# Mask matmuls issued in pairs behind even units, and base points added between expert weighings

## The diff under test

Within the last feed-forward's loop over units, TensorE issues the hidden products of unit u first, and behind units 0, 2 and 4 the masks of the two units u + 2 and u + 3. In the first feed-forward, VectorE's two additions to the base points are made after the weighings of units 3 and 5 and no longer ahead of unit 0.

```diff
             for u in range(E):
-                if u + 2 < E:
+                chosen_hidden(u)
+                if u % 2 == 0 and u + 2 < E:
                     expert_masks(u + 2)
-                chosen_hidden(u)
+                    expert_masks(u + 3)
                 if u == 0:
                     transposes(5, lambda j: xn[:, j, :, :], "xn", 3, [1], m=P)
...
-            dve.wait_ge(sem("pidx"), 3)
-            for c0, col in ((0, 1), (J * GP1, 2)):
-                vw = base1[:, c0:c0 + J * GP1]
+
+            def base_points(col):
+
+                dve.wait_ge(sem("pidx"), 3)
+                vw = base1[:, (col - 1) * J * GP1:col * J * GP1]
                 step(v.tensor_scalar(vw, vw, pf[:, col:col + 1], None, ALU.add))
...
                 v.tensor_tensor(hid, hid, bank(6 + u % 2, 0, F0, [1, 512]), ALU.mult).then_inc(sem("hw"), 1)
+                if u in (3, 5):
+                    base_points(1 if u == 3 else 2)
```

## The program it belongs to

```python
# first feed-forward: top-2 of 8 experts, all experts computed and weighed
h = jax.nn.gelu(xf @ w1 + bb1, approximate=False)
y = h @ w2 + bb2
acc + we[:, None] * y
...
# second convolution: where to sample
loc = grid + kg + off
lx = jnp.clip(loc[..., 0], 0.0, W - 1.0)
...
# last feed-forward: one expert per token (argmax), capacity C
buf = jnp.zeros((E, C, D), dtype=h.dtype).at[idx, pos_safe].set(x, mode='drop')
hmid = jax.nn.relu(jnp.einsum('ecd,edf->ecf', buf, w1) + b1[:, None, :])
ybuf = jnp.einsum('ecf,efd->ecd', hmid, w2) + b2[:, None, :]
```

## Where the time went without the edit

| | us |
|---|---|
| median of three runs | 274.34 |
| the profiled execution | 273.77 |
| its span | 272.0 |
| TensorE busy | 230.9 (85%) |
| VectorE busy | 191.2 (70%) |
| chain that ended last, share of TensorE / VectorE | 39% / 30% |
| two gate matmuls (L848) back to back, at 105.83 us | 0.60 |
| VectorE idle before the fifth / seventh weighing (L1425) | 1.13 / 1.32 |
| TensorE busy from 240.00 to 250.00 | 10.00 |

### Its profile

One profiled execution on the slowest core, in us unless ns is written; L12 is line 12 of the kernel. 1 busy time (PEld: TensorE's weight loads), 2 busy tenths in 40 slices (PEclk: granted clock), 3 DMA queues, 4 the chain that ended last, 5 costly groups with the idle time before them and its releaser, 6 DMA issues.

```text
span 272.0 us, 3157 instructions
## 1 busy us (share of the span) xinstructions
PE 230.9 (85%) x1006; PEld 131.3 (48%) x1011; DVE 191.2 (70%) x480; ACT 60.2 (22%) x102; POOL 136.6 (50%) x195
## 2 busy tenths in 40 slices
PE   0999988987999979979798777789899988999980
PEld 0736467863345623224524233557577856434430
DVE  7797889997894886473506799898877138425486
ACT  1221953210001282614114000101001212311000
POOL 5400009885990619712600899999997002000760
PEclk9999999999999889999999999999999999999996
DMA  3526991000000000000059000000000000000000
GB/s 93 173 69 147 208 227 70 0 2 0 2 0 1 2 1 1 0 0 2 0 123 202 2 4 0 0 2 0 2 0 0 0 2 1 0 2 0 0 19 19
DMA packets 5760, 9.39 MB, mean 35 GB/s; under 512 B 2390, under 2 KB 2926, under 8 KB 5742
## 3 DMA queue, kind: packets, MB, share of 16 engines
q1 hardware_dynamic: 5742, 9.18, 14.5%
HBM read 7.48 MB, written 1.69 MB: 34 GB/s over the span
## 4 chain that ended last, share of the span: by engine, by line
PE 39%; DVE 30%; POOL 16%; issue 7%; ACT 6%; DMA 1%; DVEq 1%; ACTq 0%; POOLq 0%
POOL ring L265 13%; PE ps L1058 5%; PE ps L960 4%; PE ps L810 4%; DVE ps L1225 3%; PE ps L928 3%; PE ps L792 3%; PE ps L986 2%; DVE cm L1172 2%; DVE ring L289 2%; PE ps L725 2%; PE ps L862 2%; POOL big L554 2%; PE ps L840 2%; PE ps L978 1%
## 5 line engine op out<-in xcount | busy, mean ns | idle before, releaser
L265 POOL TENSOR_TENSOR ring<-big 128x384 f32<-128x384 f32 x72 | 57.7, 850 | 16.9 <-DMA big<-pad 16.5
L299 POOL TENSOR_TENSOR big<-big 128x512 f32<-128x512 f32 x30 | 31.9, 1092 | 34.7 <-DMA big<-pad 30.0
L960 PE MATMUL ps<-ring,ident 128*128 128x384 f32 x100 | 36.0, 499 | 8.4 <-POOL ring L265 5.6
L1555 DVE TENSOR_TENSOR ps<-ps,ring 128x384 f32<-128x384 f32 x46 | 25.8, 560 | 6.4 <-PE ps L960 5.1
L960 PEld LDWEIGHTS ps<-ring,ident 128*128 128x128 f32 x100 | 17.7, 190 | 23.1 <-DVE ring L265 5.0
L435 POOL TENSOR_TENSOR rstd<-veps,mhalf 128x4 f32<-128x4 f32 x8 | 8.2, 1027 | 38.9 <-DVE veps L1124 38.8
L792 PE MATMUL ps<-ring,ident 128*128 128x192 f32 x126 | 23.8, 337 | 3.8 <-DVE ring L289 3.6
L792 PEld LDWEIGHTS ps<-ring,ident 128*128 128x128 f32 x126 | 20.1, 190 | 7.6 <-DVE ring L289 7.6
L716 PE MATMUL ps<-zero 128*128 128x512 bf16 (+1 forms) x96 | 21.8, 372 | 0.3 <-issue 0.2
L554 POOL TENSOR_TENSOR big<-big 128x256 f32<-128x256 f32 (+1 forms) x12 | 7.6, 633 | 28.4 <-DVE big L1638 27.8
L265 DVE TENSOR_TENSOR ring<-big,ps 128x384 f32<-128x384 f32 x36 | 19.4, 545 | 0.1
(11 more groups left out here) (282 smaller groups left out, 399.5 us busy)
## 6 DMA issues: line engine op xcount, KB each, us to landing
big<-pad SPq DMA_DIRECT2D x8, 392.0 KB, 9.7
big<-pad SPq DMA_DIRECT2D x8, 240.0 KB, 5.6
w<-in_w_dram SPq DMA_DIRECT2D x2, 512.0 KB
w<-in_w_dram SPq DMA_DIRECT2D x2, 256.0 KB
pad<-img SPq DMA_DIRECT2D x8, 64.0 KB, 2.1
pad<-zero SPq DMA_DIRECT2D x1, 484.0 KB, 3.8
pad<-zero SPq DMA_DIRECT2D x1, 400.0 KB, 4.3
x<-in_x_dram SPq DMA_DIRECT2D x1, 256.0 KB, 2.8
```

The costliest lines, as they stand in the source:

```text
L265: return eng.tensor_tensor(V(ring, 0, slot * SP, [[1, P], [NJ * C, 3], [C1, NJ * G1], [1, C1]]), bigv((py + dy) * SLAB1 + (dx + j0) * C, [ ...
L299: return eng.tensor_tensor(dst, bigv(wy * SLAB0 + wx * C, [C0, J * G0], [1, C0]), table, ALU.mult)
L960: mm(bank(1 + i % 2, 0, P, [1, SP]), ident[:, :], ring[:, slot * SP:slot * SP + SP], start=(n == 0), stop=(n == len(srcs) - 1)).then_inc(s ...
L1555: v.tensor_tensor(acc, acc, ring[:, slot * SP:slot * SP + SP], ALU.add).then_inc(sem("s_add"), 1)
```

## Timing with the edit

Faster: a run takes 0.92% less time than it did.

The kernel after took 272.45 us (median of 20 runs) beside 274.59 us of the kernel before on the same chips (20 runs). The ratio is 0.9908, with a 95% interval of 0.9883 to 0.9933: 2.5 us less (1.8 to 3.2). It compares the means of the runs that lie within 1.5% of their kernel's fastest, which leaves out 275.13 and 274.62 us of the kernel after and 277.82 us of the kernel before, so it differs a little from the quotient of the medians (0.9922). The profiled execution took 271.43 us with a span of 269.7 us, against 273.77 and 272.0.

A forecast was written before the change was run, and what follows sets the result against it. The prediction took TensorE's chain to bound the last feed-forward nearly without a break and its bias products to limit the first. Gains of 1.1 + 0.35 + 0.3 = 1.75 us from 274.34 gave 272.6 us, range 272.0 to 273.5.

The forecast's parts named there:

- the 0.3 us of the moved base additions: First feed-forward: weighings start 0.55 us sooner, but TensorE's bias products run to 103.43 us, so only 0.3 us comes through.
- the order of masks and hidden products: Last feed-forward, on TensorE: hidden product first and masks in pairs save 1.1 + 0.35 = 1.45 us.
- unit 0's hidden product: Last feed-forward: issued first, it fills about 1.1 us of TensorE's 1.19 us wait for ScalarE's copy.
- The rest of this part: Last feed-forward: three fewer changes of kind of matmul, at about 0.13 us each, are worth 0.35 us.
- VectorE's masked inputs would stay ahead: Last feed-forward: masked inputs stay at least one unit ahead of TensorE, and VectorE's prefix sums start no later.
- the first gate matmul: First feed-forward: it ends at 102.02 us, while the two base additions hold VectorE from 101.11 to 102.63 us.
- The additions' own cost: First feed-forward: the moved additions fall into VectorE idle times of 1.13 and 1.32 us, where even 1.1 us each fits.
- The slower side: Additions overrun their gaps against GpSimd; pairs hold hidden products behind VectorE, some 0.5 us at each of three: 274.9 us, chance 0.03.

## Review

### Why the prediction was right, and where it was mis-sized

The forecast was 272.6 us with a range of 272.0 to 273.5, a gain of 1.75 us in two parts, 1.45 in the last feed-forward and 0.3 in the first. The kernel took 272.45 us in the median; by the ratio of 0.9908 it gained 2.5 us (1.8 to 3.2). Both parts gained, both by the mechanism named. But the gain forecast lies just below what was measured, and that the time came out 0.15 us from the forecast is in part luck: the sum started from 274.34 us, while the kernel before took 274.59 us beside the kernel after. The term of the sum that was mis-sized is the 0.3 us of the moved base additions, worth up to 1.4 us.

**Main cause: the order of masks and hidden products, 1.67 us (forecast 1.45).** A unit of the last feed-forward is a pair of experts and half of the tokens: a mask matmul spreads the one-hot choice, VectorE masks the input by it, and TensorE makes the hidden product. From the first masked input to the first token product the last feed-forward took 20.24 us in the profile before, 20.23 with the base additions alone moved, 18.57 after, and 18.57 with the mask order alone changed (that kernel took 0.996 of before, 0.9925 to 0.9995, which is 1.1 us, 0.1 to 2.1). Step by step:

- TensorE waited 1.19 us for ScalarE's copy of the transposed one-hots, and unit 0's hidden product, which doesn't need it, would fill that: forecast 1.1 us. With the hidden products put first and masks left single, the way from the transposes to the next instruction fell from 1.82 to 0.71 us, that is by 1.11. Right.
- The rest of this part was put at 0.35 us, for fewer changes between mask and hidden matmuls and cheaper pairs. It came to 1.67 - 1.11 = 0.56. (Three changes at the forecast's 0.13 us would be 0.39, not 0.35.) The forecast looked for part of it in the hidden products, as 1.81 us a unit in a row against 1.98 behind a mask; these are lengths of records that overlap. From start to start, eight units took 14.53 us before and 14.50 after. The masks themselves gave 0.31 us (six single ones took 1.90, three pairs 1.59), and the small matmul groups between the units 0.22. With single masks behind the hidden products the stretch took 19.37 us, so pairing is worth 0.80 us on top, of which 0.24 makes good what the new order itself costs. The rows of the three kernels read: a hidden unit with a mask right behind it 1.89 to 1.92 us from start to start (once 1.81, behind the transposes), with another hidden unit behind it 1.75 to 1.77; two masks in a pair 0.53, two single ones 0.63. Single masks behind hidden products touch six units, pairs only three.
- VectorE's masked inputs would stay ahead, and its prefix sums would start no later. Right: TensorE has no idle time in the last feed-forward's stretch of the kernel after, and the prefix sums start at 243.26 us, 13.98 us behind the first masked input against 15.26 before.

**The base additions: 0.3 us forecast, 0 to 1.4 in the traces, by the clock of the execution.** The forecast held VectorE's delay against the time at which TensorE's bias products ended in that one profile (103.43 us). But TensorE was late there, which the stretches looked at beforehand, from 99 us on and all at full clock, did not show. It ran at the lower of its two levels in part of the stretch before (granted clock 0.72 in 92 to 96 us and 0.80 in 96 to 99), and reached the bias products 13.92 us behind the first residual addition of the first feed-forward (VectorE, at 88.03 us); at full clock it needs 12.98 or 12.99 in three other profiles. VectorE's way through the additions hardly varies: the first output product comes 16.30 or 16.31 us behind the residual addition wherever VectorE sets it. TensorE's own way is 14.92 us at full clock. So the additions in their old place cost 1.39 us at full clock, where the kernel with pairs of masks ahead of the hidden products, which kept them there, shows TensorE idle for 0.94 and 0.21 us ahead of the gates. In an execution like the profile before they cost 0.44 us, an estimate: TensorE needs 1.94 us from the bias products to the first output product, and 13.92 + 1.94 = 15.86. They cost nothing where TensorE came to the bias products at 14.41 us, as with the masks alone changed. The profiled execution of the kernel after had the full clock, which is why its way from the residual addition to the first output product is 1.38 us shorter than before. The forecast also took the first gate matmul to end at 102.02 us. By its place, 0.31 us ahead of the bias products like the second gate of the kernel after, that record is the second gate: the trace holds only 14 of the 16 gate matmuls. The weighings could thus have started earlier than it reckoned, which did not change its sum, as TensorE's bias products bound it.

What this is worth in the mean is an estimate. The measured 2.5 less the masks' 1.67 leaves 0.9 us (0.2 to 1.5 by the interval); the same arithmetic with TensorE's way in each of the seven profiles gives 0.44 and 0.49 us, 1.38 or 1.39 in three, and nothing in two, 0.73 us in the mean. The kernel with the additions alone moved took 0.9986 (0.9949 to 1.0023), 0.4 us less: it allows that but doesn't show it. The subtraction also takes the clock elsewhere in the kernel to be alike, which is not shown: the runs of the kernel after had a mean granted clock of 0.982, two other series of the kernel before 0.979 and 0.978, and over all single runs a clock lower by 0.001 goes with about 0.14 us more. So the 1.39 us rests on the traces, and the mean share stays open between nothing and 1.5 us.

The Trainium skill, page "TensorE: Matmul & The Clock Gate", section "What's actually happening", has the clock gate pass either all pulses or half of them, and nothing between. The traces agree: four hidden matmuls took 1.13 or 2.08 us, and in single microseconds the profile before reads 0.50 from 94 to 97 us and 1.00 from 98 us on, so its mean of 0.72 in 92 to 96 us is a mix of both.

**The additions' own cost.** The forecast took the 1.52 us of the two additions as they stood and allowed 1.1 us for each in its gap. Made before GpSimd is released, both took 0.78 us and the first output product came at 15.55 us, 0.76 earlier. In the kernel before, the second addition ended at 102.63 us, just behind GpSimd's memset (101.25 + 1.22 = 102.47): half of what VectorE saved was a wait for GpSimd. In the idle times the additions took 0.36 and 0.70 us, once 2.20 us, and delayed no matmul. GpSimd loses in turn: the 0.36 us one began at 104.86 us, 0.08 us ahead of a GpSimd instruction that then took 0.77 us, where the median of its kind is 0.61.

The Trainium skill, page "SBUF — State Buffer", section "Who interferes with whom", has VectorE and GpSimd share one port pair as an exclusive lock, and names `tensor_scalar` among the operations that can take it. The traces agree: an addition is not slowed in proportion but ends 0.16 us behind GpSimd's instruction, behind the memset (102.47 and 102.63 us) as behind the last of four instructions in a row (109.62 and 109.78 us).

**The slower side.** A kernel of 274.9 us was to come from additions that overrun their gaps and pairs that wait for VectorE. The overrun was seen once (2.20 us, with the additions alone moved); it delayed a weighing by 0.8 us and no matmul. The pairs never waited for VectorE.

### What to carry to other kernels

- When two engines race to one point, a profile shows only the later one, and the margin between them holds for that execution. Measure each engine's way from a common landmark, in more than one profile where the TensorE clock varies: here the same move was worth 0, 0.44 or 1.39 us.
- Where an engine waits for a copy, issue work that doesn't need the copy first, and group the small matmuls of another kind: filling the wait gave 1.11 us, grouping kept 0.24 of it from going back and added 0.56 us.
- An instruction that a second engine can hold up should stand in slack or ahead of the signal that releases that engine, not between that signal and a critical step.

### What the hardware showed that was not expected

- The low stretches of TensorE's clock fall in other places from one execution to the next, in instruction streams that are the same up to there. In the first feed-forward the granted clock was low from about 94 to 97 us in two profiles, 94 to 101 in one, 99 to 103 in one, and nowhere in three. Ahead of the one at 99 us TensorE had been busy for 1.17 of 3 us; two of the three undisturbed profiles had just the same 1.17 us there, the third 1.63.
- A hidden matmul group of 1.75 us takes 1.9 us from start to start when a mask matmul of eight rows in bf16 stands behind it. What makes the 0.15 us was not tried.
- One VectorE addition of 0.36 us lasted 2.20 us, until four GpSimd instructions in a row had ended.
- The filler matmuls at 12.5 us, the same eight in each kernel, took 4.96 to 6.59 us, and the landmark at 88 us varied by 1.2 us, only partly in step (5.27 and 6.09 us of filler both went with 87.72). The three kernels with paired masks were the three latest; by their code nothing should bind the two, and one profile each can't settle it.
